# Merging the partitions' edge sums into nodes: masks at once, gathers in place, transposition and product a tile apart

## What was changed

Which tails belong to which node is written as one table: a second small table holds each partition's first target, and `openb` is the last target of a partition where the next partition begins with the same one, and -1 elsewhere. One comparison, one multiply-add and one maximum over 50 x 125 columns give the masked maxima of all nodes. GpSimd gathers all 50 tiles of last rows straight into the result's own place, whose rows are three elements longer, and signals per group of ten tiles. The small per-node scalars are computed for ten tiles at once. TensorE transposes the weights of tile t + 1 before it multiplies those of tile t, with two buffers each. The input rows are added to `y` while the merge runs, the node rows after it in a sweep of their own, both loaded in chunks of five tiles; the last sweep issues the update of tile t, the statistics of tile t - 1 and the aggregate of tile t - 2. The loops over tiles are unrolled.

```diff
+    first_tab = nc.dram_tensor("first_tab", (R, 1), I32).ap()
...
-        lastb = sb(top, "lastb", [R, R])
+        lastb, openb = sb(top, "lastb", [R, R]), sb(top, "openb", [R, R])
         endp, endi = sb(top, "endp", [R, NT]), sb(top, "endi", [R, NT], I32)
-        x1_all = sb(top, "x1", [128, NT, D])
-        x1 = x1_all[0:R]
+        x1_all = sb(top, "x1", [128, NT, EW])
+        x1, merged = x1_all[0:R, :, 0:D], x1_all[0:R]
+        scn = sb(top, "scn", [R, NT, 2])
...
+                        act.dma_start(first_tab, dsti[:, 0:1]).then_inc(g_tab, 16)
                         act.dma_start(sub_tab, subd[:]).then_inc(g_tab, 16)
-                    act.wait_ge(g_tab, 33)
-                    act.dma_start(lasti[:], bcast(last_tab.rearrange("p a -> (p a)"), R)).then_inc(g_ids, 16)
+                    act.wait_ge(g_tab, 49)
+                    act.dma_start(lasti[:, 0, :], bcast(last_tab.rearrange("p a -> (p a)"), R)).then_inc(g_ids, 16)
+                    act.dma_start(lasti[:, 1, :], bcast(first_tab.rearrange("p a -> (p a)"), R)).then_inc(g_ids, 16)
...
-                    dve.wait_ge(g_ids, 32)
-                    then(dve.tensor_copy(lastb[:], lasti[:]))
+                    dve.wait_ge(g_ids, 48)
+                    then(dve.tensor_copy(lastb[:], lasti[:, 0, :]))
...
+                    then(dve.tensor_copy(openb[:], lasti[:, 1, :]))
+                    then(dve.tensor_tensor(openb[:, 0:R - 1], lastb[:, 0:R - 1], openb[:, 1:R], ALU.is_equal))
+                    then(dve.memset(openb[:, R - 1:R], 0.0))
+                    then(dve.scalar_tensor_tensor(openb[:], lastb[:], 1.0, openb[:], ALU.add, ALU.mult))
+                    dve.tensor_scalar(openb[:], openb[:], 1.0, None, ALU.subtract)
...
+                rows_in = sb(ctx, "rows_in", [R, 2, 5, D])
...
+                p_s, p_w = p_x[0:2], p_x[2:4]
...
+                t_er = [sem(f"t_er{g}") for g in range(NG)]
...
-                    with sp.Fori(0, NT // 2) as i:
-                        for b in range(2):
-                            sp.wait_ge(t_hrf[b], 1)
-                            sp.sem_inc(t_hrf[b], -1)
-                            sp.dma_start(hr[:, b, :], node_tab[ds(i * SR + b * R, R), :]).then_inc(t_hr[b], 16)
-                    with sp.Fori(0, NT // 2) as i:
-                        for b in range(2):
-                            sp.wait_ge(t_xf[b], 1)
-                            sp.sem_inc(t_xf[b], -1)
-                            sp.dma_start(xt[:, b, :], x[ds(i * SR + b * R, R), :]).then_inc(t_x[b], 16)
+                    for n, (tab, width) in enumerate([(x, D)] * 10 + [(node_tab, D)] * 10):
+                        if n >= 2:
+                            sp.wait_ge(t_xf, n - 1)
+                        r0 = n % 10 * 5 * R
+                        for rows in by_rows:
+                            sp.dma_start(rows_in[rows, n % 2], tab[r0:r0 + 5 * R, 0:width].rearrange("(j p) c -> p j c", p=R)[rows]).then_inc(t_x[n % 2], 16)
...
-                    with pool.Fori(0, NT // 2) as i:
-                        for b in range(2):
-                            pool.wait_ge(t_erf[b], 1)
-                            pool.sem_inc(t_erf[b], -1)
-                            pool.tensor_copy(tidx[:, b:b + 1], endi[:, ds(i * 2 + b, 1)]).then_inc(s_pool, 1)
-                            pool.wait_ge(s_pool, 1)
-                            pool.sem_inc(s_pool, -1)
-                            pool.indirect_dma_start(er[:, b, :], None, edge_tab,
-                                                    bass.IndirectOffsetOnAxis(ap=tidx[:, b:b + 1], axis=0)).then_inc(t_er[b], 16)
+                    pool.tensor_copy(tidx[:], endi[:]).then_inc(t_idx, 1)
+                    pool.wait_ge(t_idx, 1)
+                    for t in range(NT):
+                        pool.indirect_dma_start(merged[:, t, :], None, edge_tab,
+                                                bass.IndirectOffsetOnAxis(ap=tidx[:, t:t + 1], axis=0)).then_inc(t_er[t // GN], 16)
...
-                    pe.wait_ge(t_tail, 32)
-                    pe.matmul(p_w[0:R, 0:R], tails[:, D + 1:D + 2].broadcast_to([R, R]), idn[0:R, 0:R], start=True, stop=True).then_inc(t_pm, 1)
-                    with pe.Fori(0, NT):
-                        pe.wait_ge(t_w, 1)
-                        pe.sem_inc(t_w, -1)
-                        pe.transpose(p_w[0:R, 0:R], wgt[:], idn[0:R, 0:R]).then_inc(t_pw, 1)
-                        pe.wait_ge(t_wt, 1)
-                        pe.sem_inc(t_wt, -1)
-                        pe.matmul(p_s[0:R, 0:D + 1], wt[:], tails[:, 0:D + 1], start=True, stop=True).then_inc(t_ps, 1)
+                    pe.wait_ge(t_tail, 16)
+                    pe.matmul(p_t[0][0:R, 0:R], tails[:, D + 1:D + 2].broadcast_to([R, R]), idn[0:R, 0:R], start=True, stop=True).then_inc(t_pm, 1)
+
+                    def turned_weights(t):
+                        pe.wait_ge(t_w, t + 1)
+                        pe.transpose(p_w[t % 2][0:R, 0:R], wgt[:, t % 2, :], idn[0:R, 0:R]).then_inc(t_pw, 1)
+
+                    turned_weights(0)
+                    for t in range(NT):
+                        if t + 1 < NT:
+                            turned_weights(t + 1)
+                        pe.wait_ge(t_wt, t + 1)
+                        if t >= 2:
+                            pe.wait_ge(t_u, t - 1)
+                        pe.matmul(p_s[t % 2][0:R, 0:D + 1], wt[:, t % 2, :], tails[:, 0:D + 1], start=True, stop=True).then_inc(t_ps, 1)
+                    pe.wait_ge(t_u, NT)
...
-                    with act.Fori(0, NT // 2) as i:
-                        for b in range(2):
-                            act.wait_ge(t_mm, 1)
-                            act.sem_inc(t_mm, -1)
-                            act.activation(c[:, b, 5:6], c[:, b, 2:3], ACT.Exp)
-                            act.activation(c[:, b, 6:7], c[:, b, 3:4], ACT.Exp)
-                            act.activation(wgt[:], mm[:, b, :], ACT.Exp, bias=c[:, b, 1:2]).then_inc(t_w, 1)
-                            act.wait_ge(t_pw, 1)
-                            act.sem_inc(t_pw, -1)
-                            act.activation(wt[:], p_w[0:R, 0:R], ACT.Copy).then_inc(t_wt, 1)
-                            act.wait_ge(t_u, 1)
-                            act.sem_inc(t_u, -1)
-                            act.activation(junk[:], tile_of(x1, i * 2 + b), ACT.Square, accum_out=ss[:, ds(i * 2 + b, 1)]).then_inc(t_sq, 1)
+                    def weighted(t):
+                        if t % GN == 0:
+                            act.wait_ge(t_c, t // GN + 1)
+                            g = slice(t, t + GN)
+                            act.activation(c5[:, g], c2[:, g], ACT.Exp)
+                            act.activation(c6[:, g], c3[:, g], ACT.Exp).then_inc(t_c5, 1)
+                        act.activation(wgt[:, t % 2, :], mm[:, t, :], ACT.Exp, bias=cn[:, t:t + 1]).then_inc(t_w, 1)
+
+                    weighted(0)
+                    for t in range(NT):
+                        act.wait_ge(t_pw, t + 1)
+                        if t >= 2:
+                            act.wait_ge(t_ps, t - 1)
+                        act.activation(wt[:, t % 2, :], p_w[t % 2][0:R, 0:R], ACT.Copy).then_inc(t_wt, 1)
+                        if t + 1 < NT:
+                            weighted(t + 1)
+                    for t in range(NT):
+                        act.wait_ge(t_h, t + 1)
+                        if t >= 2:
+                            act.wait_ge(t_sq, t - 1)
+                        act.activation(junk[:, t % 2, :], x1[:, t, :], ACT.Square, accum_out=ss[:, t:t + 1]).then_inc(t_sq, 1)
...
-                    def weights(t, b, got):
...
-                    def merge(t, b):
...
+                    dve.wait_ge(t_pm, 1)
+                    then(dve.tensor_copy(mtb[:], p_t[0][0:R, 0:R]))
+                    then(dve.tensor_tensor(mm[:], openb[:].unsqueeze(1).broadcast_to([R, NT, R]), nid[:].unsqueeze(2).broadcast_to([R, NT, R]),
+                                           ALU.not_equal))
+                    then(dve.scalar_tensor_tensor(mm[:], mm[:], -BIG, mtb[:].unsqueeze(1).broadcast_to([R, NT, R]), ALU.mult, ALU.add))
+                    then(dve.tensor_reduce(mmax[:], mm[:], AX.X, ALU.max))
+                    def centred(g):
+                        c = slice(g * GN, (g + 1) * GN)
+                        top_ = merged[:, c, D + 1]
+                        dve.wait_ge(t_er[g], 16 * GN)
+                        then(dve.tensor_tensor(mmax[:, c], mmax[:, c], top_, ALU.max))
+                        dve.tensor_tensor(seen[:, c], merged[:, c, D + 2], nid[:, c], ALU.is_equal)
+                        dve.tensor_scalar(cn[:, c], mmax[:, c], -1.0, None, ALU.mult)
+                        dve.tensor_tensor(c2[:, c], top_, mmax[:, c], ALU.subtract)
+                        then(dve.tensor_tensor(c3[:, c], mmax[:, c], scn[:, c, 1], ALU.add))
+                        then(dve.tensor_scalar(c4[:, c], c3[:, c], -1e9, None, ALU.max))
```

(159 more changed lines are left out.)

## The program it belongs to

```python
xn = _layernorm(x)
# graph layer: h = direction * magnitude of xn @ W.T + b
scores = h_src @ a_s + h_tgt @ a_t
mx = maximum(segment_max(scores, tgt), -1e9)
ex = exp(scores - mx[tgt])
se = segment_sum(ex, tgt)
agg = segment_sum(h_src * (ex / (se[tgt] + 1e-10))[:, None], tgt)
hc = h + agg
hp = tanh(norm(hc)) * hc / norm(hc)
gnn = where(norm(hp) > 0.95, hp * (0.95 / (norm(hp) + 1e-8)), hp)
x = x + gnn + mixer(xn)
x = x + ffn(_layernorm(x))        # LSTM, argmax-weighted prefix and suffix sums
```

## The kernel as it stood

| | before |
|---|---|
| time, median of 3 runs | 15828.59 us (15820.24 to 15832.08) |
| the profiled execution's time | 15820.17 us |
| its span | 15818.4 us |
| PE busy | 12963.0 us (82%) |
| DVE busy | 7102.6 us (45%) |
| ACT busy | 6999.9 us (44%) |
| POOL busy | 2772.8 us (18%) |

### One profiled run, no edit

The page is one execution under the profiler, slowest core; times in us unless marked ns, Lnnn a source line. Parts: engine busy times, 40 slices in busy tenths (PEclk is TensorE's granted clock), DMA queues, the critical chain, the costliest instruction groups (busy, mean ns, idle before and its releaser), DMA issues. The chain is left out here.

```text
span 15818.4 us, 1973085 instructions
## 1 busy us (share of the span) xinstructions
PE 12963.0 (82%) x904808; PEld 11460.8 (72%) x904808; DVE 7102.6 (45%) x46491; ACT 6999.9 (44%) x42423; POOL 2772.8 (18%) x4549
## 2 busy tenths in 40 slices
PE   3586675776613899999999999999999999999998
PEld 2465564655503788888888888888888888888886
DVE  4655656556534333333333333333333333333335
ACT  2363453634410344444444444444444444444443
POOL 4472653726510000000000000000000000000000
PEclk7788888887857999999999999999999999999998
DMA  3252442424411000000000000000000000000000
GB/s 76 83 152 65 130 126 79 149 67 127 124 25 64 24 2 2 2 2 2 2 2 2 2 2 2 2 2 2 2 2 2 2 2 2 2 2 2 2 2 18
DMA packets 672943, 542.58 MB, mean 34 GB/s; under 512 B 537533, under 2 KB 588743, under 8 KB 660554
## 3 DMA queue, kind: packets, MB, share of 16 engines
q1 hardware_dynamic: 450530, 316.56, 6.9%
q0 software_dynamic: 221600, 223.50, 5.8%
q10 hardware_dynamic: 674, 0.93, 0.0%
HBM read 286.57 MB, written 252.14 MB: 34 GB/s over the span
## 5 line engine op out<-in xcount | busy, mean ns | idle before, releaser
L1446 PE MATMUL p_g<-ring,wh 128*32 128x16 f32 x800000 | 8204.4, 186 | 696.3 <-DVE ring L1545 592.4
L1446 PEld LDWEIGHTS p_g<-ring,wh 128*32 128x32 f32 x800000 | 7592.1, 109 | 1471.5 <-DVE ring L1545 1151.3
L1487 ACT ACTIVATE cell<-p_g 128x3 f32<-128x3 f32 x12500 | 2173.7, 174 | 5562.0 <-PE p_g L1446 5562.0
L1539 DVE CUSTOM_DVE_ANT_1 cj<-cell 128x4 f32<-128x4 f32 x12500 | 2044.4, 164 | 5660.3 <-ACT cell L1487 5660.3
L1490 ACT ACTIVATE tc<-cell 128x1 f32<-128x1 f32 x12500 | 2481.7, 199 | 0.0
L1545 DVE SCALAR_TENSOR_TENSOR ring<-og,tc 128x1 f32<-128x1 f32 x12500 | 1999.9, 160 | 773.3 <-ACT og L1492 2.1
L1580 POOL COPY hist<-ring 128x6 f32 x2501 | 471.7, 189 | 10447.5 <-POOLq L1579 10447.5
L402 POOL DMA_INDIRECT eb<-node_tab,eidx x1650 | 2063.0, 1250 | 626.6 <-issue 445.3
L1492 ACT ACTIVATE og<-p_g 128x1 f32<-128x1 f32 x12500 | 2046.9, 170 | 2.3 <-PE p_g L1446 2.0
L1420 PE MATMUL p_g<-xq,idn 128*32 128x24 f32 (+3 forms) x80032 | 1614.6, 189 | 60.0 <-PEq L1433 15.3
L1420 PEld LDWEIGHTS p_g<-xq,idn 128*32 128x32 f32 x80032 | 1254.6, 110 | 231.9 <-issue 15.4
(11 more groups left out here) (218 smaller groups left out, 7530.4 us busy)
## 6 DMA issues: line engine op xcount, KB each, us to landing
edge_tab<-eb SPq DMA_DIRECT2D x96, 1391.1 KB
edge_tab<-eb SPq DMA_DIRECT2D x96, 758.8 KB
eb<-node_tab,eidx POOLq DMA_INDIRECT x1650, 5.5
xp_tab<-xo SPq DMA_DIRECT2D x50, 500.0 KB, 2.6
xq<-xp_tab SPq DMA_DIRECT2D x1251, 8.0 KB, 1.7
xq<-xp_tab SPq DMA_DIRECT2D x1250, 12.0 KB, 1.7
x<-w_in SPq DMA_DIRECT2D x8, 1024.0 KB
hr<-node_tab SPq DMA_DIRECT2D x50, 126.0 KB
```

Of the source, the lines that this page charges most:

```text
L1446: m = pe.matmul(to[32 * q:32 * q + 32], wh[:, k, D * q + 32 * c:D * q + 32 * c + 32], ring[:, (s - 1) % TS, k:k + 1].broadcast_to([128, w] ...
L1487: act.activation(cell[:, s, k, 0:6:2], gate_at(h, u, k)[:, :, 0], ACT.Tanh).then_inc(l_s[k], 1)
L1539: dve.tensor_tensor_reduce(cj[:, k, :].rearrange("p (a b) -> p a b", a=2), cell[:, s, k, 0:4].rearrange("p (a b) -> p a b", a=2), cell[:, ...
```

## Measured

New time over old: 0.969, so faster.

| | before | after |
|---|---|---|
| time, median of 4 runs | 15824.42 us (15808.60 to 15832.08) | 15329.40 us (15327.84 to 15330.55) |
| ratio | | 0.969 (0.9678 to 0.9702) |
| the profiled execution's span | 15818.4 us | 15328.1 us |
| DVE busy | 7102.6 us (45%) | 6928.1 us (45%) |
| PE busy | 12963.0 us (82%) | 12930.1 us (84%) |

What follows compares the result with a forecast made beforehand. The prediction took the 700 us stage as a chain of latencies with nothing overlapping it. Its terms, 24 + 98 + 38 + 9 + 55 + 7 = 231 us, remove 469 us; with a few us back it forecast 15363 us, range 15322 to 15408.

Steps and rivals of the forecast that it cites:

- a chain of latencies: Stage between edge work and input projection, 700 us: a wait after almost every step, 10.5 us a tile, no engine near that.
- The last sweep: Final sweep over the tiles, skewed: 485 + 428 ns and a short aggregate, estimated 1.1 us a tile, 55 us.
- Masks and first scalars: Start of the stage: three mask passes over 6250 columns at 6.5 us each, 20 us, with the first scalars 24 us.
- The 50 tiles: Merge: TensorE's product 1.19 us plus transposition 0.6 us, so 1.8 us a tile, 90 us.
- the five seams: Merge, between groups of tiles: VectorE's group work adds some 8 us.
- Node rows: Adding node rows after the merge: 50 passes of 485 ns, 24 us; 38 us estimated with the 640 KB chunks awaited.
- Factors and preparation: Factors before the last sweep stay at some 9 us; preparation before the projection stays at about 7 us.
- a few us: Start of the kernel: the second table and its broadcast give back a few us of the gain.
- The strongest way to be slower: Recurrence or mixing stages: larger row pitch or unrolled code slows them over 3%, above 470 us, near 15900 us; slower 0.02.

## Looking back

### Why the prediction was right, and where its terms were off

The main cause of the 495.0 us is that one stage ran as a chain of small dependent steps and latencies, with no engine near its limit, and the change removed most links of the chain: the stage fell from 699.6 to 202.0 us, its VectorE instructions in the merge from 901 to 158. The forecast called the stage a chain of latencies, put the whole gain on the path because nothing runs beside the stage, and found 469 us. The runs show that mechanism for about two thirds of the gain; the rest was not tested apart.

The parts, as far as the runs separate them (the gathers were added to the kernel before, the others taken out of the kernel after, so they need not add up exactly):

- **Steps for many nodes at once.** With masks and scalars computed tile by tile, but two tiles ahead, the kernel gained only 344.7 us, 150 us less than the whole change. A step on 125 partitions by 1 column takes 0.15 to 0.16 us in the records and starts about 0.31 us after the one that it waits for, as the lines below show; on 10 columns it takes 0.17 us and the next still starts 0.31 us after it. A mask pass over 6250 columns takes 6.7 us for all 50 tiles. Prepared one tile ahead, the kernel waited another 109 us for TensorE. This is the largest single part that was shown.
- **Gathers without waits.** Alone on the kernel before, with VectorE's loop unrolled, they gained 110.9 us (ratio 0.9929), of 147.5 us that VectorE had waited for gathers. So the wait for gathers was under a quarter of the gain and not what set the tile.
- **The last sweep.** It went from 156.2 to 39.6 us. With a wait put back after each of its operations the kernel took 34.7 us more and the stage 40.4; the rest, some 80 us, goes with the addition of the input, the copy of the statistics and the loop's own steps, which left the sweep, and was not tested apart. That addition is ten passes of 1.48 us in the merge now.
- **Transposition a tile apart.** With the two kept together the kernel took 16.9 us more, the stage of its profiled run 23.3 us.
- These parts come to some 395 to 405 us (110.9, 150, the sweep's 116.6, and 16.9 or 23.3); the remaining 90 to 100 us were not separated. VectorE no longer waits for each tile's square (63.1 us before), nor for node rows tile by tile, but the sweep that adds these rows now takes 34.9 us with its denominators. The unrolled loops may have a share.

Two steps of a tile in the kernel before, the second waiting for the first:

```profile
4715.13 0.16 DVE L1211 TENSOR_TENSOR tcol<-er,nid 125x1 f32<-125x1 f32 x1
4715.44 0.16 DVE L1214 TENSOR_TENSOR tcol<-tcol 125x1 f32<-125x1 f32 x1
```

Point by point. Masks and first scalars were put at 24 us and took 27.3: the passes ran at 6.7 us each for the 6.5 forecast, and 5.0 us went to waiting for gathers. The 50 tiles, and the five seams between groups of ten where VectorE has group work, were put at 98 us, 90 and 8, and took 84.9, and here luck helped, as two errors offset in part. The tiles were too dear: 1.19 us for the product and 0.6 us for the transposition were added as if one had to end before the next began. In the kernel after, products follow one another in 1.22 us at the granted clock of 0.50, and mostly in 1.03 us where it has risen to 1.00. The forecast also took the clock of the old stage (0.50) for the new one, which averaged 0.74: it rose where transposition and product had run without a gap, and stayed at 0.50 when they were kept together and TensorE stood 0.36 us before each product. The five seams were too cheap: TensorE waited 24.9 us at them, not 8. The longest of these waits, 12.1 us, comes from gathers that the forecast had hidden under the masks and that the mask passes held up, as told below; ten additions of input rows, 1.48 us each, stand in no term of the forecast. Node rows were put at 38 us and took 34.9 with the denominators. The last sweep was the worst term: 55 us forecast, 39.6 measured. The forecast summed the durations of three operations (485 + 428 ns and a short third, 1.1 us; in the kernel after they are 449 + 413 + 158 ns, 1.02 us), while without waits between neighbours a tile advances every 0.79 us. Factors and preparation stayed, 8.2 and 7.0 us. In all the stage took 29 us less than the forecast's 231. Against this, "a few us" were allowed for the extra small table, and the stage starts 6.7 us later. VectorE's first wait does end 9.6 us later with the table, but variants of the kernel after with the same late wait start the stage anywhere from 2.1 us earlier to 4.8 us later than the kernel before, so what the table costs is open.

On the last sweep the Trainium skill, "VectorE: DVE Perf Modes", section "The DRAIN you can't avoid", reports eight copies on VectorE that took as long with a semaphore after each as with one after the last, and says that the semaphore costs nothing extra there. It is otherwise here: 1.53 us a tile with a wait after each of the three operations, 0.79 us when the skew puts work of other tiles between them.

The strongest way to be slower, that the wider rows of the result or the unrolled code slow the recurrence or the mixer, did not come: the stage's 497.6 us less its 6.7 us later start give the spans' difference of 490.3 us to 0.6 us.

### What to carry to other kernels

When a stage's engines are all far from busy, count its dependent steps: a narrow one cost about 0.31 us here on 1 column and on 10, so doing a step once for many tiles was worth more (150 us) than taking away the wait for gathers (110.9 us). Size new back-to-back work by the distance from start to start, not by summed durations, and chained work by the distance with its waits. An order that looks one tile ahead may need two: the product of a tile can stand behind the next tile's preparation.

### What the runs showed of the hardware

Gathers that GpSimd began while VectorE ran an operation with two inputs in SBUF ended only after that operation. The timeline of the kernel after, of VectorE and GpSimd:

```profile
4276.15 6.67 DVE L1174 TENSOR_TENSOR mm<-openb,nid 125x6250 f32<-125x6250 f32 x1
4276.55 7.36 POOL L1092 DMA_INDIRECT x<-edge_tab,tidx  x1 [0.30 <-issue]
...
4282.98 6.67 DVE L1176 SCALAR_TENSOR_TENSOR mm<-mm,mtb 125x6250 f32<-125x6250 f32 x1 [0.15 <-DVEq L1170]
4284.22 6.52 POOL L1092 DMA_INDIRECT x<-edge_tab,tidx  x1 [0.30 <-issue]
...
4289.80 6.66 DVE L1177 TENSOR_REDUCE mmax<-mm 125x50 f32<-125x6250 f32 x1
4291.04 1.21 POOL L1092 DMA_INDIRECT x<-edge_tab,tidx  x1 [0.30 <-issue]
```

Two gathers took 7.36 and 6.52 us instead of 1.21 and ended 1.1 us after the pass that they met; under the reduction, with one input, they took 1.21 us. A gather begun during an addition of input rows (1.49 us) took 2.47 us, and also ended 1.1 us after it. The gathers behind them came 11.5 us later, and VectorE then waited 5.0 and 13.3 us for the first two groups. The Trainium skill, "SBUF — State Buffer", section "Who interferes with whom", says that a VectorE operation with two SBUF inputs contends with a GpSimd instruction that reads SBUF, and that on this chip a reduction never contends; the trace agrees. Passes placed behind the gathers, or gathers given a head start, were not tried.

One more store of 125 integers and a broadcast of them to 125 partitions, added behind like ones, moved the end of VectorE's wait for both by 9.6 us. The first broadcast is issued 1.5 us later (25.32 instead of 23.85 us), behind the extra store; from its issue to VectorE's copy it is then 19.7 us for two broadcasts, where it was 11.6 us for one. What in the transfers takes that long was not looked into.
